# A graph-attention layer with routed experts on 8 cores: the first half's centring on GpSimd, one queue for the loads, and a new order of head and tail

## The chip, the cores and the metric

The kernel runs on the 8 cores of one Trainium2 chip; every core computes one of the 8 batch rows of x, with the same code and no exchange. The time of a run is that of the slowest core, in microseconds (us) on the device. A core has TensorE (PE), VectorE (DVE), ScalarE (ACT), GpSimd (POOL) and SyncE (SP), which run side by side and wait for each other by semaphores only; SBUF and PSUM are its memories, and 16 DMA engines move data to and from DRAM.

## The reference

Cut to what matters, for one batch row (x is 1024 x 128; `ln` is the layernorm without scale):

```
xn = ln(x)
q, k, v = xn @ Wq.T + bq, xn @ Wk.T + bk, xn @ Wv.T + bv        # 4 heads of 32
scores = clip(q @ k.T / sqrt(32), -10, 10)                      # per head, 1024 x 1024
scores = where(adj == 0, -10, scores)
attn = softmax(scores, over each chunk of 128 keys apart)
out = concat(sum over the 8 chunks of attn @ v) @ Wo.T + bo + xn
x1 = x + ln(out) * gamma + beta
x2 = ln(x1)
logits = x2 @ Wg + bg + bias                                    # 8 experts
combine = softmax over the two largest logits, 0 for the others
y = sum over e of combine[e] * (relu(x2 @ W1[e] + b1[e]) @ W2[e] + b2[e])
result = x1 + y
```

## The kernel before

The queries are worked in two halves of 512 (`c` or `qc`), the keys in eight chunks of 128 (`k`); the attention has G = 16 iterations, one for each half and chunk, and each treats two pairs of heads. In iteration i, PE makes the scores (L483), DVE clips them and applies the mask in the same operation (L885, by bounds made from adj at L873), ACT takes the exponential (L705), and two iterations later PE makes the sums over a chunk's keys (L493) and the context (L503), ACT the inverse of the sums by logarithm and exponential (L712, L718), DVE after three iterations multiplies them (`normalise`, L900), and POOL adds the chunk's context to the half's (`add_context`, L346). Float32 operands of PE are kept as an upper and a lower part, each exact for its fp32r format; making those is a good part of the work of ACT, DVE and POOL (L688, L853, L351, L353, L791, L428, L1085).

Behind a half's last chunk stand, in this order: `out_project` (PE, L515), `residual` (DVE, L905), `stats2` (L912, L916), 1/sqrt of the variance (POOL L323 and L325 for half 0, ACT L678 and L680 for half 1), `centre` (DVE, L924: subtract the mean, times gamma), `scale_and_add` (POOL, L332 and L336, half 0) or `norm2` (DVE, L935, half 1), `stats3` (L912), `norm3` (L944), `turn_x2` (PE transposes, L522), `copy_x2` (ACT, L726 and L727), the lower part of x2 (`lower_x2`, L953), `gates` (PE, L529) and `choose` (DVE, 13 small steps, L968 to L998, with one exponential by ACT, L731). Half 0 does this inside iterations 11 to 15 of half 1. The chosen weights are turned (`turn_comb`, L535), copied (L735, L738), and then each expert's weight of every token must be spread over 128 partitions: for experts 0 and 1 PE multiplies with a table `pick` that POOL makes (L614, L367), for experts 2 to 7 the weights go to DRAM and come back broadcast (SP, L300, L305).

The experts run as 16 steps n (8 experts for each half), `up` (PE, L598), `relu` (ACT, L783), `weighted` (DVE, L1077), upper and lower part of the hidden values (L791, L428), `down` (PE, L635, L638); `up` is two experts ahead of `down`. `x2_lo`, `relu`, `weighted`, `hid_hi`, `hid_lo`, `part_ctx` and `probs` are buffers in turns; `misc`, `pden`, `pctx0`, `pctx1` and the two `scores` are PSUM banks. The four `weight_parts` of W1 and then four of W2 are made by POOL from `w_raw`; a piece of W2 is loaded into `w_raw` when W1's parts at its place are done (`s_wp`).

The order on each engine is written out by hand: an engine executes its instructions in that order, and waits at each for the semaphores named. SP's queue issues x (two pieces), adj 0 to 3, W1, the parts of k that must go through DRAM into `stack_k`, adj 4, W2 pieces 0 and 1, the same for q, adj 5, W2 pieces 2 and 3, adj 6 and 7, b2. consts and rows are issued by ACT (L672, L673).

```
            for n in range(W_PIECES):
                weight_parts(n)
            for i in range(LAG_NORM + 1, G + LAG_NORM):
                if i == 13:
                    rstd_of(mv2[:, :, :], rstd2[:, :], s_mv2, 1, s_eps2, s_r2)
                if i == 14:
                    scale_and_add()
                add_context(i - LAG_NORM)
```

## Time and profile before

| what | us |
|---|---|
| median of 3 runs | 145.48 (145.36 to 145.81) |
| the profiled execution, its own time | 145.12 |
| span of the slowest core in it, core 1 | 143.3 |
| spans of cores 0 to 7 | 140.2, 143.3, 140.3, 141.2, 139.2, 142.7, 141.6, 139.4 |
| PE busy, core 1 | 124.6 (87%) |
| DVE busy | 113.3 (79%) |
| ACT busy | 102.0 (71%) |
| POOL busy | 81.2 (57%) |

A span goes from a core's first to its last instruction; the rest of the run's time lies around it. The shares of busy time are means over stages with different limits, so they are read stage by stage. In the chain of work that ended last, PE has 39% of the span, DVE 24%, ACT 10%, DMA 9%. A row of the timeline has start, duration, engine, line and operation of one instruction or of several equal ones in a row (x8), with the tiles it writes and reads, and in brackets the engine's idle time before it and what ended that.

### The profile page before, as it was taken

What the parts mean: (1) busy time and instruction counts of PE and PEld (TensorE: products, weight loads), DVE (VectorE), ACT (ScalarE), POOL (GpSimd) and SP (SyncE); (2) the same over time, 40 slices, a digit from 0 to 9 for tenths busy, and PEclk for the clock granted to TensorE, in tenths of its full rate; (3) what the DMA queues carried; (4) which work ended last, traced back from release to release, by engine and by line L of the source; (5) the groups of instructions that cost most, each with busy time, mean ns of one, the idle gap of its engine ahead of it and who ended that gap; (6) DMA issues with size and microseconds to landing.
All of it is one profiled execution on the core that took longest, in us unless ns stands there. A gap on an engine that the chain in (4) does not pass through costs nothing.

```text
span 143.3 us, 2124 instructions; the slowest of 8 cores (139.2 to 143.3 us)
## 1 busy us (share of the span) xinstructions
PE 124.6 (87%) x664; PEld 72.5 (51%) x664; DVE 113.3 (79%) x220; ACT 102.0 (71%) x166; POOL 81.2 (57%) x79
## 2 busy tenths in 40 slices
PE   5959969989989798996686898958999999999991
PEld 5946617323323232531122444736878667688860
DVE  1268699999997999999999756779946438499990
ACT  3036456899979596895498657598888389778841
POOL 7300499940993794935670633649769733464380
PEclk9999999999999999999999999999999999999999
DMA  4879926548399800000000000176000006930002
GB/s 82 167 164 369 362 113 212 132 115 295 63 234 304 311 8 0 2 0 0 5 0 0 0 0 2 29 186 233 0 2 0 0 5 50 345 122 0 2 0 73
DMA packets 6555, 14.29 MB, mean 100 GB/s; under 512 B 752, under 2 KB 1408, under 8 KB 6416
## 3 DMA queue, kind: packets, MB, share of 16 engines
q1 hardware_dynamic: 6256, 13.68, 32.2%
q10 hardware_dynamic: 288, 0.48, 1.8%
q8 instruction: 5, 0.08, 0.2%
q14 instruction: 6, 0.05, 0.2%
HBM read 12.55 MB, written 1.61 MB: 99 GB/s over the span
## 4 chain that ended last, share of the span: by engine, by line
PE 39%; DVE 24%; issue 14%; ACT 10%; DMA 9%; DVEq 2%; ACTq 0%
DVE clipped L885 12%; PE scores L598 11%; DMA spread<-comb_rows_dram 4%; DMA xall<-in_x 4%; PE pden L493 4%; PE scores L483 3%; PE pctx L635 3%; ACT rden L718 3%; PE pden L635 3%; PE pctx L503 2%; DVE st L912 2%; PE pden L638 2%; PE pctx L638 2%; DVEq L78 1%; PE scores L463 1%
## 5 line engine op out<-in xcount | busy, mean ns | idle before, releaser
L705 ACT ACTIVATE probs<-clipped 128x1024 f32<-128x1024 f32 x32 | 33.7, 1054 | 11.4 <-DVE clipped L885 11.3
L428 POOL TENSOR_TENSOR hid_lo<-weighted,hid_hi 128x512 fp32r<-128x512 f32 x23 | 30.0, 1324 | 17.7 <-ACT hid_hi L791 17.7
L885 DVE SCALAR_TENSOR_TENSOR clipped<-scores,adj 128x1024 f32<-128x1024 f32 x32 | 37.7, 1210 | 0.6 <-PE scores L483 0.6
L346 POOL TENSOR_TENSOR ctxs<-ctxs,part_ctx 128x512 f32<-128x512 f32 x14 | 19.1, 1368 | 20.9 <-DVE part_ctx L900 20.7
L483 PE MATMUL scores<-stack_q,stack_k 128*128 128x512 f32 x64 | 21.4, 433 | 7.4 <-DVE clipped L885 7.1
L483 PEld LDWEIGHTS scores<-stack_q,stack_k 128*128 128x128 f32 x64 | 10.1, 188 | 23.4 <-DVE clipped L885 18.9
L791 ACT ACTIVATE hid_hi<-weighted 128x512 fp32r<-128x512 f32 x32 | 18.4, 633 | 0.9 <-DVE weighted L1077 0.8
L1077 DVE TENSOR_TENSOR weighted<-scores,spread 128x512 f32<-128x512 f32 x24 | 15.2, 679 | 4.2 <-ACT scores L783 3.5
L783 ACT ACTIVATE scores<-scores,consts 128x512 f32<-128x512 f32 x24 | 14.9, 661 | 3.1 <-PE scores L598 3.1
L493 PE MATMUL pden<-probs,ones 128*32 128x512 f32 x128 | 17.0, 604 | 0.0
L503 PE MATMUL pctx<-probs,v 128*32 128x512 f32 x128 | 16.7, 593 | 0.0
L598 PE MATMUL scores<-x_hi,w_hi 128*128 128x512 f32 x32 | 13.5, 422 | 2.3 <-DVE weighted L1077 2.3
L598 PE MATMUL scores<-x_lo,w_hi 128*128 128x512 f32 x32 | 12.6, 395 | 0.2 <-DVE x_lo L953 0.2
L598 PE MATMUL scores<-x_hi,w_lo 128*128 128x512 f32 x32 | 12.5, 392 | 0.0
L712 ACT ACTIVATE lnden<-pden 128x512 f32<-128x512 f32 x16 | 9.3, 583 | 3.0 <-PE pden L493 3.0
L353 POOL TENSOR_TENSOR w_lo<-w_raw,w_hi 128x512 fp32r<-128x512 f32 x8 | 10.9, 1365 | 0.7
L1085 DVE TENSOR_TENSOR hid_lo<-weighted,hid_hi 128x512 fp32r<-128x512 f32 x9 | 10.4, 1159 | 0.5 <-ACT hid_hi L791 0.5
L718 ACT ACTIVATE rden<-lnden 128x512 f32<-128x512 f32 x16 | 9.9, 622 | 0.1
L900 DVE TENSOR_TENSOR part_ctx<-pctx,rden 128x512 f32<-128x512 f32 x14 | 9.4, 679 | 0.0
L503 PEld LDWEIGHTS pctx<-probs,v 128*32 128x32 f32 x128 | 4.1, 110 | 9.9 <-issue 8.7
L598 PEld LDWEIGHTS scores<-x_hi,w_hi 128*128 128x128 f32 x32 | 6.0, 188 | 5.9 <-DVE weighted L1077 3.5
L873 DVE TENSOR_SCALAR adj<-adj 128x1024 f32<-128x1024 int32 x8 | 7.8, 969 | 1.0 <-DMA adj<-in_adj 1.0
(162 smaller groups left out, 200.7 us busy)
## 6 DMA issues: line engine op xcount, KB each, us to landing
adj<-in_adj SPq DMA_DIRECT2D x8, 512.0 KB, 10.4
spread<-comb_rows_dram SPq DMA_DIRECT2D x12, 256.0 KB, 6.7
w_raw<-in_w SPq DMA_DIRECT2D x1, 1024.0 KB, 13.4
stack_k<-qk_parts SPq DMA_DIRECT2D x4, 256.0 KB, 4.8
w_raw<-in_w SPq DMA_DIRECT2D x4, 256.0 KB, 7.0
stack_q<-qk_parts SPq DMA_DIRECT2D x4, 256.0 KB, 5.5
xall<-in_x SPq DMA_DIRECT2D x2, 256.0 KB, 6.5
out_dram<-lnden SPq DMA_DIRECT2D x4, 128.0 KB, 3.7
```

What stands on the lines that cost most here:

```text
L346: pool.tensor_tensor(ctxs[qc][:, :], ctxs[qc][:, :], part_ctx[g % 2][:, :], ALU.add).then_inc(s_add, 1)
L428: pool.tensor_tensor(hid[n % HIDS][1][:, k, :], act_m[n % HIDS][:, k, :], hid[n % HIDS][0][:, k, :].bitcast(F32), ALU.subtract).then_inc(( ...
L483: q = pe.matmul(sc[pair][:, i, :], stack[1][:, h, P * k:P * (k + 1)], stack[0][:, h, QC * qc:QC * (qc + 1)], start=True, stop=True)
L493: q = pe.matmul(pden[DH * h:DH * (h + 1), :], ones[:, :], probs[g % 3][:, h, :], start=True, stop=True)
L503: q = pe.matmul(pctx[g % 2][DH * h:DH * (h + 1), :], v[:, k, DH * h:DH * (h + 1)], probs[g % 3][:, h, :], start=True, stop=True)
L598: q = pe.matmul(sc[n % 2][:, k, :], w[:, e, cols], x[:, :], start=(at == 0), stop=(at == 2))
L705: act.activation(probs[g % 3][:, heads, :], clipped[g % 2][:, heads, :], ACT.Exp, scale=CLIP / HALF)\
L718: act.activation(rden[g % 2][:, :], lnden[g % 2][:, :], ACT.Exp, scale=-1.0).then_inc(s_R, 1)
L783: act.activation(relu_of(n, k), sc[n % 2][:, k, :], ACT.Relu, bias=b1[:, e * HC + k:e * HC + k + 1]).then_inc(s_relu, 1)
L791: act.activation(hid[n % HIDS][0][:, k, :], act_m[n % HIDS][:, k, :], ACT.Copy).then_inc(s_hh, 1)
L885: dve.scalar_tensor_tensor(out=clipped[g % 2][:, heads, :], in0=sc[pair][:, :, :], scalar=-HALF, in1=bound[:, qc, k, :].unsqueeze(1).to_br ...
L1077: dve.tensor_tensor(act_m[n % HIDS][:, k, :], relu_of(n, k), weight, ALU.mult)\
```

## The change

- **SP's queue** issues all loads: x, consts, adj 0 and 1, rows, adj 2 and 3, W1, adj 4, k's parts and stack, adj 5, q's parts and stack, adj 6 and 7, then the four pieces of W2 and b2. ACT issues none. Of the spread weights of half 0, those of expert 2 come last.
- **Head.** The transposes of x wait for two tiles at a time. DVE makes the first clip before the last stack copy of k, and the lower part of k after the second clip; ACT makes its upper part after the first exponential. The query scale, the mask bounds (still on VectorE), the order of the two clip operations and the exponential's scale change sign together; no instruction is added by it.
- **Norm of half 0.** out_project(0) stands before sums and context in iteration 11, residual and statistics on DVE in 11 and not 12. `centre(0)` on DVE goes; POOL subtracts the mean (`shift_and_scale(0)`), and after the next add_context multiplies with gamma and with 1/sqrt of the variance and adds x (`first_x1`).
- **POOL.** W2's parts are made in iterations 7 to 10 (4 to 7 before), `pick` after the second-to-last add_context, b2's parts at the end.
- **Tail.** The lower part of x2 reads PSUM; the gates of half 0 get a bank of their own; all 13 steps of choose(0) stand before normalise(14); normalise(15) stands behind the first `weighted`; residual, centring and norms of half 1 stand one expert later. PE spreads experts 0, 2 and 1 of half 0 (expert 2 into `misc`), and expert 2's relu goes to SBUF. ACT's order follows.

On POOL, in iterations 11 to 14 of the attention, where `ctxs1` is the context of the second half, `res` the first half's residual and `mv2` its mean and variance; before:

```order
L353 TENSOR_TENSOR b2_lo<-b2_raw,b2_hi 16x128
L367 TENSOR_TENSOR pick<-ident 16x1024
L346 TENSOR_TENSOR ctxs1<-ctxs1,part_ctx1 128x512
L323 TENSOR_SCALAR mv2<-mv2 128x4
L325 TENSOR_TENSOR rstd2<-mv2,neghalf 128x4
L346 TENSOR_TENSOR ctxs1<-ctxs1,part_ctx0 128x512
L332 TENSOR_TENSOR res<-res,rstd2 128x512
L336 TENSOR_TENSOR xall<-xall,res 128x512
L346 TENSOR_TENSOR ctxs1<-ctxs1,part_ctx1 128x512
```

and now:

```order
L362 TENSOR_TENSOR ctxs1<-ctxs1,part_ctx1 128x512
L327 TENSOR_SCALAR mv2<-mv2 128x4
L329 TENSOR_TENSOR rstd2<-mv2,neghalf 128x4
L336 TENSOR_TENSOR res<-res,mv2 128x512
L362 TENSOR_TENSOR ctxs1<-ctxs1,part_ctx0 128x512
L340 TENSOR_TENSOR res<-res,rows 128x512
L344 TENSOR_TENSOR res<-res,rstd2 128x512
L352 TENSOR_TENSOR xall<-xall,res 128x512
L362 TENSOR_TENSOR ctxs1<-ctxs1,part_ctx1 128x512
```

The two operations for the variance and the two of before on `res` and `xall` keep their places between the adds of `ctxs1`; a subtraction of `mv2` and a product with `rows` are new among them, and b2's parts and `pick` have left this place.

On DVE, from the last but two normalises to the first weighting; `logit` and the steps to `comb2` are the choice of half 0, `rden` the inverse sums; before:

```order
L900 TENSOR_TENSOR part_ctx0<-pctx0,rden0 128x512
L900 TENSOR_TENSOR part_ctx1<-pctx1,rden1 128x512
L953 TENSOR_TENSOR x2_lo0<-x2s,x2_hi0 128x512
L968 TENSOR_TENSOR logit<-misc,gate_bias 128x32
...
L979 TENSOR_TENSOR chosen<-misc,top 128x32
L900 TENSOR_TENSOR part_ctx0<-pctx0,rden0 128x512
L981 TENSOR_REDUCE misc<-misc 128x32
L984 SCALAR_TENSOR_TENSOR misc<-misc,chosen 128x32
...
L998 TENSOR_TENSOR comb2<-comb2 128x4x8
L900 TENSOR_TENSOR part_ctx1<-pctx1,rden1 128x512
L1077 TENSOR_TENSOR weighted0<-relu0,pctx0 128x512 x2
```

and now:

```order
L930 TENSOR_TENSOR part_ctx1<-pctx1,rden1 128x512
L982 TENSOR_TENSOR x2_lo0<-misc,x2_hi0 128x512
L999 TENSOR_TENSOR logit<-scores1,gate_bias 128x32
...
L1010 TENSOR_TENSOR chosen<-misc,top 128x32
L1012 TENSOR_REDUCE misc<-misc 128x32
L1015 SCALAR_TENSOR_TENSOR misc<-misc,chosen 128x32
...
L1029 TENSOR_TENSOR comb2<-comb2 128x4x8
L930 TENSOR_TENSOR part_ctx0<-pctx0,rden0 128x512
L1105 TENSOR_TENSOR weighted0<-relu0,pctx0 128x512 x2
L930 TENSOR_TENSOR part_ctx1<-pctx1,rden1 128x512
```

Both last normalises have moved back, one behind the choice and one behind the first `weighted`, and the first operation of the choice reads another bank.

The diff, with repeated and unchanged lines left out:

```diff
-RELU_IN_PSUM = (*range(2, E), *range(E + 2, NQ * E))
+RELU_IN_PSUM = (*range(3, E), *range(E + 2, NQ * E))
...
+W2_PARTS_AT = {7: 0, 8: 1, 9: 2, 10: 3}
...
-        weight_bank = ((pctx[0], pctx[1]), (pctx[1], misc))
+        weight_bank = ((pctx[0], pctx[1], misc), (pctx[1], misc))
+        gate_bank = (sc[1][:, 1, 0:TC * E], misc[:, 0:TC * E])
...
-            for i in range(4):
-                load_adj(i)
+            sp.dma_start(consts[:, :], t["consts"]).then_inc(s_consts, 16)
+            load_adj(0)
+            load_adj(1)
+            sp.dma_start(rows[:, :], t["rows"].partition_broadcast(P)).then_inc(s_rows, 16)
+            load_adj(2)
+            load_adj(3)
...
+            load_adj(4)
...
-            load_adj(4)
-            load_w2(0)
-            load_w2(1)
+            load_adj(5)
...
-            load_adj(5)
-            load_w2(2)
-            load_w2(3)
...
+            for i in range(W_PIECES):
+                load_w2(i)
...
                 sp.wait_ge(s_ck, 16 * (c + 1))
-                for e in range(SPREAD_PE, E):
+                for e in (*range(SPREAD_PE + 1, E), SPREAD_PE) if c == 0 else range(SPREAD_PE, E):
                     if c == 1:
...
-            def scale_and_add():
+            def shift_and_scale(i):
...
-                pool.wait_ge(s_ctr, 1)
-                pool.wait_ge(s_r2, 1)
-                pool.tensor_tensor(block, block, rstd2[:, :].unsqueeze(2).to_broadcast([P, TC, D]), ALU.mult)\
-                    .then_inc(s_scaled, 1)
-                pool.wait_ge(s_scaled, 1)
+                if i == 0:
+                    pool.wait_ge(s_mv2, 1)
+                    q = pool.tensor_tensor(block, block, mv2[:, :, 0:1].to_broadcast([P, TC, D]), ALU.subtract)
+                elif i == 1:
+                    pool.wait_ge(s_scaled, 1)
+                    pool.wait_ge(s_rows, 16)
+                    q = pool.tensor_tensor(block, block, row(R_GAMMA).unsqueeze(1).to_broadcast([P, TC, D]), ALU.mult)
+                else:
+                    pool.wait_ge(s_scaled, 2)
+                    pool.wait_ge(s_r2, 1)
+                    q = pool.tensor_tensor(block, block, rstd2[:, :].unsqueeze(2).to_broadcast([P, TC, D]), ALU.mult)
+                q.then_inc(s_scaled, 1)
...
+            def first_x1():
...
+                block = res[:, :, :]
+                pool.wait_ge(s_scaled, 3)
...
+                add_context(i - LAG_NORM)
+                if i == 12:
+                    rstd_of(mv2[:, :, :], rstd2[:, :], s_mv2, 1, s_eps2, s_r2)
+                    shift_and_scale(0)
...
-                    rstd_of(mv2[:, :, :], rstd2[:, :], s_mv2, 1, s_eps2, s_r2)
-                if i == 14:
-                    scale_and_add()
-                add_context(i - LAG_NORM)
-                if 4 <= i < 4 + W_PIECES:
-                    weight_parts(W_PIECES + i - 4)
-                if i == 11:
-                    pool.wait_ge(s_b2, 16)
-                    into_parts(b2_raw[:, :], [part[:, :] for part in b2], 2 * W_PIECES)
+                    shift_and_scale(1)
+                    shift_and_scale(2)
+                    first_x1()
+                if i in W2_PARTS_AT:
+                    weight_parts(W_PIECES + W2_PARTS_AT[i])
+                if i == 17:
...
+            pool.wait_ge(s_b2, 16)
+            into_parts(b2_raw[:, :], [part[:, :] for part in b2], 2 * W_PIECES)
...
 
-                pe.wait_ge(s_xn, c + 1)
                 for n in range(TC):
+                    if n % 2 == 0:
+                        pe.wait_ge(s_xn, 2 * c + n // 2 + 1)
                     q = pe.transpose((misc, pden)[c][:, P * n:P * (n + 1)], xn[:, TC * c + n, :], ident[:, :])
...
                 pe.wait_ge(s_x2, c + 1)
+                if c == 1:
+                    pe.wait_ge(s_m, HC * 3)
                 for n in range(TC):
...
                 pe.wait_ge(s_x2h, c + 1)
+                if c == 0:
+                    pe.wait_ge(s_c, 2 * G)
                 for n in range(TC):
-                    q = pe.matmul(misc[:, E * n:E * (n + 1)], x2s[:, P * n:P * (n + 1)], wg, start=True, stop=True)
+                    q = pe.matmul(gate_bank[c][:, E * n:E * (n + 1)], x2s[:, P * n:P * (n + 1)], wg, start=True, stop=True)
                 q.then_inc(s_g, 1)
...
                     project(0, 1, misc)
+                if i == 11:
+                    out_project(0)
                 if LAG_PV <= i <= G:
...
                     context(i - LAG_PV)
-                if i == 11:
-                    out_project(0)
                 if i == 15:
...
-                        pe.wait_ge(s_wp, 18)
+                        pe.wait_ge(s_wp, 2 * W_PIECES)
...
+                if n == 1:
+                    pe.wait_ge(s_top, 2)
...
                         pe.wait_ge(s_pick, 1)
-                    pe.wait_ge(s_pc, G - 1 + e)
+                    if e < 2:
+                        pe.wait_ge(s_pc, G - 1 + e)
+                    else:
+                        pe.wait_ge(s_cr, 1)
                 elif e == 0:
...
                     if c == 0:
+                        pe.wait_ge(s_wp, 2 * (2 * W_PIECES + 1))
                         pe.wait_ge(s_m, HC)
...
-            up(1)
+            up(1, (0,))
...
-            up(2, (0,))
-            for e in range(SPREAD_PE):
-                spread_weight(0, e)
-            up(2, (1,))
+            up(1, (1,))
+            spread_weight(0, 0)
+            spread_weight(0, 2)
+            up(2)
+            spread_weight(0, 1)
...
+            copy_stack(1, 2)
+            for i in range(G):
+                if i == 15:
+                    rstd_of(mv3[:, :, :], rstd3[:, :], s_mv3, 1, s_eps3, s_r3)
+                exp(i, 0)
+                if i == 0:
+                    upper_part(1, 1, pctx[0], 3)
+                if i == 1:
+                    copy_v(0, pctx[1], 4)
+                if i >= LAG_LN:
+                    ln_sums(i - LAG_LN)
+                if i == 15:
+                    one_over_sums(i - LAG_INV)
+                exp(i, 1)
+                if i == 1:
+                    copy_v(1, pctx[0], 5)
+                if i == 2:
+                    upper_part(0, 1, misc, 6)
+                if LAG_INV <= i < 15:
+                    one_over_sums(i - LAG_INV)
+            copy_x2(0)
+            ln_sums(G - 2)
+            one_over_sums(G - 2)
+            exp_difference(0)
...
+            ln_sums(G - 1)
+            one_over_sums(G - 1)
...
                                           ALU.subtract, ALU.mult)
-                q.then_inc(s_xn, 1)
+                    if n % 2 == 1:
+                        q.then_inc(s_xn, 1)
 
...
-                dve.scalar_tensor_tensor(out=clipped[g % 2][:, heads, :], in0=sc[pair][:, :, :], scalar=-HALF,
+                dve.scalar_tensor_tensor(out=clipped[g % 2][:, heads, :], in0=sc[pair][:, :, :], scalar=HALF,
...
-                                         op0=ALU.max, op1=ALU.min).then_inc(s_c, 1)
+                                         op0=ALU.min, op1=ALU.max).then_inc(s_c, 1)
...
-            def centre(c):
...
-                dve.wait_ge(s_mv2, c + 1)
+            def centre():
...
+                dve.wait_ge(s_mv2, 2)
...
-                    tile = (res, attn_out)[c][:, n, :]
+                    tile = attn_out[:, n, :]
...
-                dve.wait_ge(s_ctr, 2)
+                dve.wait_ge(s_ctr, 1)
...
                 upper, lower = x2p[0]
-                dve.wait_ge(s_x2s, 1)
                 dve.wait_ge(s_x2h, 1)
-                dve.tensor_tensor(lower[:, :], x2s[:, :], upper[:, :].bitcast(F32), ALU.subtract).then_inc(s_x2l, 1)
+                dve.tensor_tensor(lower[:, :], misc[:, :], upper[:, :].bitcast(F32), ALU.subtract).then_inc(s_x2l, 1)
 
...
                 if i < 2:
+                    if c == 0 and i == 1:
+                        dve.wait_ge(s_x2l, 1)
                     dve.wait_ge(s_g, c + 1)
                     dve.wait_ge(s_gb, 1)
-                    q = dve.tensor_tensor((logit[:, :, :], logit_bank)[i], misc[:, 0:TC * E].rearrange("p (n e) -> p n e", n=TC),
+                    q = dve.tensor_tensor((logit[:, :, :], logit_bank)[i], gate_bank[c].rearrange("p (n e) -> p n e", n=TC),
                                           gate_bias[:, :].unsqueeze(1).to_broadcast([P, TC, E]), ALU.add)
...
             copy_stack(0, 3)
-            copy_stack(1, 3)
             for i in range(G):
...
                 if i == 0:
-                    lower_part(1, 1, pctx[0], 3)
+                    copy_stack(1, 3)
                 if i == 3:
...
                 clip(i, 1)
+                if i == 0:
+                    lower_part(1, 1, pctx[0], 3)
                 if i >= LAG_NORM:
...
                     make_bound(1 + BOUND_AT.index(i))
-                if i == 12:
+                if i == 11:
                     residual(0)
                     stats2(0)
-                if i == 13:
-                    centre(0)
                 if i == 14:
...
             lower_x2()
-            for step in range(BEFORE_EXP):
+            for step in range(TOP_STEPS):
                 choose(0, step)
             normalise(G - 2)
-            for step in range(BEFORE_EXP, TOP_STEPS):
-                choose(0, step)
-            normalise(G - 1)
 
...
                 c, e = divmod(n, E)
-                if e < SPREAD_PE:
+                by_pe = e < len(weight_bank[c])
+                if by_pe:
                     weight = weight_bank[c][e][:, :]
...
                 if k == 0:
-                    if e < SPREAD_PE:
-                        dve.wait_ge(s_cb, SPREAD_PE * c + e + 1)
+                    if by_pe:
+                        dve.wait_ge(s_cb, ((1, 3, 2), (4, 5))[c][e])
                     else:
...
                 if n == 0:
+                    normalise(G - 1)
+                if n == 1:
                     residual(1)
                     stats2(1)
-                if n == 1:
-                    centre(1)
                 if n == 2:
+                    centre()
+                if n == 3:
                     norm2()
                     stats3(1)
-                if n == 3:
+                if n == 4:
                     norm3(1)
```

## Rows read from the trace of the kernel before

**Rows 1.** Cores: span and mean granted TensorE clock of the slowest and fastest.
```profile
core 1: 143.3 us, clock 0.998
...
core 4: 139.2 us, clock 0.987
```

**Rows 2.** Windows, core 1: start:end, length, busy time (instructions) per engine, PEclk, DMA.
```profile
66.00:79.00 13.00, 8.75 (x56) 2.79 (x60) 12.96 (x26) 9.59 (x15) 6.41 (x7) 1.00 0.00 1
...
100.20:134.30 34.10, 33.92 (x151) 26.22 (x152) 24.03 (x47) 27.56 (x51) 20.27 (x17) 1.00 0.21 55
```

**Rows 3.** Timeline, core 1: start, duration, engine, line, operation [idle before, releaser].
```profile
6.07 0.87 DVE L833 BATCH_NORM_STATS2 st<-xall 128x6 f32<-128x128 f32 x4 [4.78 <-DMA xall<-in_x]
...
8.03 1.12 DVE L845 TENSOR_SCALAR xn<-xall,mv,rstd 128x128 f32<-128x128 f32 x4 [0.67 <-ACT rstd L680]
...
9.20 0.33 PE L444 MATMUL misc<-ident,xn 128*128 128x128 f32 x1 [0.87 <-DVE xn L845]
...
29.35 0.35 SPq L259 DMA_DIRECT2D adj<-in_adj  x1
...
31.15 0.73 PE L483 MATMUL scores<-stack_q,stack_k 128*128 128x512 f32 x2
```

**Rows 4.** Windows, core 1, of the head: columns as in rows 2.
```profile
0.00:5.00 5.00, 3.36 (x15) 3.36 (x16) 0.40 (x9) 1.28 (x1) 3.29 (x13) 1.00 0.59 104
0.00:6.00 6.00, 4.36 (x20) 4.36 (x21) 0.40 (x9) 1.28 (x1) 3.29 (x13) 1.00 0.65 126
```

**Rows 5.** Timeline of VectorE, core 1: two of the eight mask bounds.
```profile
46.54 0.69 DVE L873 TENSOR_SCALAR adj<-adj 128x1024 f32<-128x1024 int32 x1 [1.03 <-DMA adj<-in_adj]
...
52.87 1.37 DVE L873 TENSOR_SCALAR adj<-adj 128x1024 f32<-128x1024 int32 x1
```

**Rows 6.** Timeline, core 1, around the first half's norm.
```profile
57.18 1.68 POOL L346 TENSOR_TENSOR ctxs<-ctxs,part_ctx 128x512 f32<-128x512 f32 x1 [1.80 <-DVE part_ctx L900]
...
63.10 0.68 DVE L900 TENSOR_TENSOR part_ctx<-pctx,rden 128x512 f32<-128x512 f32 x1
...
65.79 0.24 POOL L323 TENSOR_SCALAR mv<-mv 128x4 f32<-128x4 f32 x1 [0.63 <-DVE mv L916]
66.11 1.05 POOL L325 TENSOR_TENSOR rstd<-mv,neghalf 128x4 f32<-128x4 f32 x1
...
68.46 2.16 DVE L924 SCALAR_TENSOR_TENSOR res<-res,mv,rows 128x128 f32<-128x128 f32 x4
...
70.70 1.04 POOL L332 TENSOR_TENSOR res<-res,rstd 128x512 f32<-128x512 f32 x1 [0.75 <-DVE res L924]
...
71.82 1.29 POOL L336 TENSOR_TENSOR xall<-xall,res 128x512 f32<-128x512 f32 x1
...
73.41 0.85 DVE L912 BATCH_NORM_STATS2 st<-xall 128x6 f32<-128x128 f32 x4
```

**Rows 7.** Timeline, core 1: pick table, then the way to the experts.
```profile
59.61 1.88 POOL L367 TENSOR_TENSOR pick<-ident 16x1024 fp32r<-16x1024 f32 x1
...
80.11 1.76 DVE L953 TENSOR_TENSOR x_lo<-x2s,x_hi 128x512 fp32r<-128x512 f32 x1 [0.97 <-ACT x_hi L727]
...
85.66 0.20 DVE L984 SCALAR_TENSOR_TENSOR misc<-misc,chosen 128x32 f32<-128x32 f32 x1 [1.62 <-ACT chosen L731]
...
88.84 1.28 DVE L1077 TENSOR_TENSOR weighted<-relu,pctx 128x512 f32<-128x512 f32 x2 [1.27 <-PE pctx L614]
...
90.57 0.47 PE L598 MATMUL scores<-x_hi,w_hi 128*128 128x512 f32 x1
...
96.63 0.50 PE L598 MATMUL scores<-x_hi,w_hi 128*128 128x512 f32 x1 [1.74 <-DVE weighted L1077]
...
100.19 0.50 PE L598 MATMUL scores<-x_hi,w_hi 128*128 128x512 f32 x1 [0.54 <-DVE weighted L1077]
```

**Rows 8.** Windows, core 4: columns as in rows 2.
```profile
68.00:70.00 2.00, 0.85 (x3) 0.42 (x4) 2.00 (x3) 1.27 (x2) 1.92 (x2) 1.00 0.00 0
...
71.00:74.00 3.00, 3.00 (x17) 0.48 (x9) 2.97 (x12) 2.40 (x6) 0.78 (x1) 0.50 0.00 0
```

42 lines of the change are left out of this document (8 added, 34 removed).

## The prediction

> **What bounds the kernel now.** I began with the spans and clocks of the cores: core 1 is the slowest, 143.3 us, core 4 the fastest with 139.2 [rows 1]. The profiled run took 145.12 us, so 1.82 us lie around core 1's span; the median of the runs shown is 145.48, 0.36 above the profiled one. My sum is made on core 1 against 145.12, and 0.36 is added at the end. Then I cut core 1's span into stages and compared busy times in each [rows 2]. From 66 to 79 us DVE works 12.96 of 13.00, while PE works 8.75: DVE is the bound of the second half's softmax, in which the first half's norm is made. From 100.20 to 134.30 PE works 33.92 of 34.10, DVE 24.03: the experts' matmuls are the bound, and the work in that stretch is the same after the change. So the question is what the change does to the moment when up(5), the sixth expert's first matmul, starts; before it is at 100.19 [rows 7]. Whatever is saved ahead of it counts fully, and nothing behind it does.
>
> **Head: the loads.** The first statistics start at 6.07, waiting for x, and the first transpose at 9.20 [rows 3]. Until 6.00 the DMA engines moved 126 GB/s x 6.00 = 756 KB, until 5.00 104 x 5.00 = 520 KB [rows 4]. x's first piece has 262 KB; consts (276 KB, on ScalarE's queue) ran beside it, and the other 220 KB is x's second piece and what is in flight. After the change consts is queued on SP behind both pieces of x, so x's first piece needs 262 + 220 = 482 KB, which was moved at about 4.7. That is **-1.3 us**, an estimate from the rate of the same stretch. Its bounds are -0.6 (half of consts' bytes still come first, since the engines take turns) and -2.0. Consts then lands near 8, and its first use is behind the transposes, at 9.20 - 1.3 + 0.3; I take it as just hidden. If it is late, that is within the lower bound. Waiting for two tiles in place of four lets the first transposes start beside the last two DVE steps, which take 1.12 us for all four [rows 3]; half of it is 0.56, and since the last transpose still needs the last tile I take **-0.25** (0 to -0.5).
> The adjacency loads and rows move behind or between, but bounds are made on DVE in the same order, and the exchange of negation, min and max changes no instruction's shape: 0. The lower part of k is made after the second clip, some 1.2 us later. The queue saw k's stack landed at 29.35, and PE used it at 31.15 [rows 3], so 1.8 of slack falls to 0.6; with a faster head the slack goes with it. It costs nothing, at worst 1 us.
>
> **Middle: the loads of the bounds.** DVE waited 1.03 us for the sixth adjacency piece at 46.54 [rows 5]. The two W2 pieces that stood ahead of it now come last, so this goes: -1.03. But POOL now makes W2's parts beside bounds that DVE makes in i = 7 to 10. A bound took 0.69 at 46.54 and 1.37 at 52.87 beside such work [rows 5]: +0.15 to +0.7 for it, I take +0.15. Net **-0.9** (-0.3 to -1.1).
>
> **Centring of the first half.** out_project(0) goes ahead of sums and context in i = 11, where it must wait for POOL's add, which ran from 57.18 for 1.68 us, to 58.86 [rows 6]. Behind PE's wait are sums and context, DVE has its clips of the same step to cover it, and residual and statistics one step earlier are the same work: 0. If that cover is gone, it costs PE the 1.2 us that the sums and the context of one head pair wait. Centring by DVE (2.16 us at 68.46) goes away. The normalise that started at 63.10 had residual and statistics behind it and now has them in front, so it ends near 65.5. From there POOL's chain is, in queue order: add 1.29, epsilon 0.24, power 1.05, subtract 1.04, add 1.29, times gamma 1.2, times rstd 1.04, add x 1.29, and about 0.07 between each two, together **9.0 us**, so the third statistics (those of x after the attention) can start at 74.6; before they started at 73.41 [rows 6]. The subtraction and the gamma product are not in the trace; I bound each from 1.04 (the scaling at 70.70) to 1.29 (the add at 71.82), or 1.68 if DVE is in its way. DVE reached them at 73.41 with 2.16 us of centring; by my order of its new queue it reaches them at 71.4 and waits 3.2 us, and PE runs dry behind it, since the last chunk's clips stand behind these statistics on DVE. So what DVE saves it waits off, and the end of this stage is 1.2 us later (0 to +3).
>
> **The route to the experts.** Between 80 and 101 us some things are faster and some later [rows 7]. Faster: the lower part of x2 read PSUM at about 0.68 us, as the same shape of DVE operation with one PSUM operand at 63.10 did [rows 6], in place of 1.76 at 80.11. The 13 steps of the choice no longer wait 1.62 us at 85.66, nor is a normalise between them: with the chain above they begin at 82.45, take 2.95 us (ten of some 0.19, three over wide tiles of 0.43, and the exponential's 0.2 on ACT from step to step) and are done at 85.4; before, six steps of 0.2 still stood behind 85.66. The waits of 1.74 us at 96.63 and 0.54 at 100.19 are for weights spread by DMA, which for expert 2 now come from PE. Later: the second-to-last normalise and POOL's add behind it come after the choice (the add ends at 87.4), and POOL now makes the pick table behind that, 1.88 us, as at 59.61: 89.4. Every spread on PE waits for it, and so the first weighting starts at 90.0, not 88.84. The last normalise stands behind that and ends at 91.9, POOL's add at 93.3, and the second projection starts there. The fourth expert then starts 3.5 us later than the 90.57 of before, at 94.1. Behind it lie 9.62 us to up(5), of which 1.74 + 0.54 = 2.28 are waits that the late start uses up, and I take off 0.44 for PE work now ahead of it (one more spread and the second product of expert 2): 94.1 + 9.62 - 2.72 = 101.0. Against 100.19 that is **+0.85**, and it takes in the 1.2 us of the stage before (bounds -0.5, +2.5).
>
> **Sum.** -1.3 - 0.25 - 0.9 + 0.85 = -1.6 us. 145.12 - 1.6 = 143.5; with 0.36, **143.9**. Other cores have the same loads and chains; core 4 would go from 139.2 to about 137.6, so core 1 remains the slowest.
>
> **Where the skill speaks.** The head term rests on consts leaving the way of x. The Trainium skill, page "DMA: Bandwidth & Descriptors", section "Issuing engines are not separate DMA queues", says that queues of different issuers are served by the same engines and interleave, so a transfer on another queue is not out of the way. The rates agree: the 756 KB moved by 6.00 us are more than x has. By that rule consts does share with x before the change, but the adjacency pieces, which are next on SP, would also be interleaved with x by engines that are done with their share, before as after; the time would then be that of (a). For POOL's chain the page "GPSIMD Engine Reference", section "Specifications", says that GpSimd shares SBUF ports with VectorE when the latter has two SBUF inputs. A clip reads its scores from PSUM, so by it the chain is not slowed, and the chain would stay at 9.0 us; but a normalise has its second input in SBUF too and one in PSUM, and the 1.68 at 57.18 stands beside work that is not of the kind which the page names, so the trace bears the rule out only in part. With every operation at 1.68 the sum would be that of (d).
>
> **Rivals.** (a) The queue doesn't matter: whatever stands behind x in the queues fills the engines in the same way, and x lands at the same time. For it speaks that the bytes moved by 6.00 are three times the first piece, against it that consts' and x's bytes make up all of them. Then the -1.3 falls away and half of the -0.25: 143.9 + 1.4 = **145.3**. Chance .12. (b) The gain is larger: the head brings 2.0 and POOL's chain is as short as 8 us, each of its gaps nothing: 143.9 - 0.7 - 0.9 = **142.3**. Chance .15. (c) The clock. PE is idle in my order of the changed kernel for some 5 us, from about 72.5. On core 4 the granted clock was 1.00 until 70.00, then 0.50 from 71.00 to 74.00, after PE had worked 0.85 of 2.00 us between 68.00 and 70.00 [rows 8]; core 1 had it at 1.00 throughout. 0.50 is 1.2 GHz. With the longer pause it would come on all cores. 3 us at half clock cost 1.0 to 1.5 us of PE work where PE is behind, of which I expect about 1.1 on the path: **145.0**. Chance .15. (d) Slower: POOL's eight operations run at 1.68 (as at 57.18) and not at 1.29, because DVE's normalises and residuals fall beside them. The chain is then 9.0 + 6 x 0.4 = 11.4 us (the two of rstd stay), the third statistics start at 77, and x2, the choice and all of the experts follow 2.4 us later: 143.9 + 2.4 = **146.3**. It decides from a chain of some 10.6 us on: then the 1.6 us that the sum brings are gone. The row of 1.68 speaks for it; the other adds, all at 1.29 [rows 6], speak against it. Chance .13.
>
> **How the numbers follow.** Forecast 143.9 (.45), b .15, a .12, c .15, d .13. 0.3% of 145.48 is 0.44 us, about what a measurement can tell from no change: 145.04 to 145.92. The forecast with its own range (142.9 to 145.0) and b are faster by that; a and half of c are the same; half of c counts as faster; d is slower: faster .65, same .20, slower .15. The range leaves out d from 146.0 on and the low end of b: 141.9 to 146.0.
>
> **What would show it.** Right, if in the profile of the changed kernel the first statistics start at 4.0 to 5.5 us; no wait for adjacency near 46 us; a DVE gap of about 3 us in front of the third statistics, released by POOL's last addition of the chain; the first spread on PE released by the pick table; the fourth expert some 3.5 us later in the stage and no waits in front of experts 4 and 5. Wrong would be a first statistics at 6 us (a), PE's clock at 0.50 after the pause on core 1 (c), POOL operations of 1.6 us and more in the chain (d), or a wait that I didn't list: for rows on DVE's output bias near 14 us, for the stack of k near 30 us, or for W2's parts in front of the first down projection.

## The result, and the profile after

| | before | after |
|---|---|---|
| median | 145.64 us (4 runs, 145.36 to 146.44) | 150.03 us (4 runs, 149.94 to 151.01) |
| ratio | | 1.0307, 95% interval 1.0247 to 1.0367 |
| span of the slowest core | 143.3 (core 1) | 148.2 (core 2) |
| mean granted clock of the cores | 0.986 to 1.000 | 0.942 to 0.974 |

The change makes the kernel 3.1% slower; the forecast was 143.9 us. Every ratio here is of executions in the faster of two states that the chip shows, every median is of all executions, so the two need not agree in the last digits. The cores view already shows where to look: core 1 is the one that [rows 1] show with 143.3, and the granted clock of every core is below the lowest of before.

```profile
core 1: 145.1 us, clock 0.974
core 2: 148.2 us, clock 0.942
```

The page's strips of PE's busy time and of its granted clock, in 40 slices of the slowest core, show two stretches of a lower clock, each behind slices in which PE was half idle (5 and 3 tenths, then 4 and 4; a slice is 3.7 us):

```profile
PE   5989978989999953999944999979999999999991
...
PEclk9999999999999997589999556999999999999999
```

The windows of core 2, cut as [rows 2] are (length; busy time and instructions of PE, PEld, DVE, ACT, POOL; clock):

```profile
54.00:66.00 12.00, 8.20 (x42) 3.67 (x44) 6.91 (x16) 4.50 (x6) 5.69 (x6) 0.72 0.00 0
66.00:79.00 13.00, 9.87 (x72) 3.29 (x63) 10.02 (x18) 9.49 (x15) 9.63 (x9) 1.00 0.01 2
79.00:90.50 11.50, 10.48 (x46) 5.00 (x50) 7.47 (x22) 6.99 (x12) 3.65 (x3) 0.60 0.00 1
```

From 54 to 66 us no engine is the bound: PE works 8.20 of 12.00 us, and that at a mean clock of 0.72, DVE 6.91. From 66 to 79 DVE works 10.02 of 13.00, where [rows 2], of core 1, have 12.96. From 79 to 90.5 the clock is 0.60.

**The head**, core 1, for [rows 3]: the change first, then one row of the kernel before:

```profile
1.64 7.40 PE L565 MATMUL misc<-ident 128*128 128x128 f32 x38 [1.64 <-POOL ident L390]
4.03 0.87 DVE L862 BATCH_NORM_STATS2 st<-xall 128x6 f32<-128x128 f32 x4 [2.74 <-DMA xall<-in_x]
...
8.88 0.60 PE L464 MATMUL misc<-ident,xn 128*128 128x128 f32 x4
...
15.88 0.70 PE L503 MATMUL scores<-stack_q,stack_k 128*128 128x512 f32 x2
...
16.69 1.23 DVE L915 SCALAR_TENSOR_TENSOR clipped<-scores,adj 128x1024 f32<-128x1024 f32 x1
```

```profile
16.25 0.70 PE L483 MATMUL scores<-stack_q,stack_k 128*128 128x512 f32 x2
```

The first statistics start at 4.03, not 6.07. But PE makes 19 matmuls of the identity ahead of its first transpose, as before (x38 in the row), and they run until 9.04: the transposes start at 8.88, against 9.20 in [rows 3], and the first scores at 15.88, against 16.25. That is 0.37 us gained, where the prediction had 1.55. The first clip starts at 16.69, against 18.54 before, 1.85 us earlier, but most of that only comes from its new place ahead of the last stack copy: the ninth clip (iteration 4) starts at 32.59, against 32.96, again 0.37. On core 2, the slowest, the first scores gain 0.38 us (15.15 against 15.53), although the first statistics gain only 0.06 there (4.35 against 4.41); on cores 0, 4 and 7 the scores start 0.05 to 0.28 us later than before.

**The middle**, core 2, the place of the loss (timeline rows, columns as in [rows 3]):

```profile
47.40 0.62 POOL L367 TENSOR_SCALAR w_hi<-w_raw 128x512 fp32r<-128x512 f32 x1 [1.62 <-DMA w_raw<-in_w]
...
50.62 1.07 POOL L367 TENSOR_SCALAR w_hi<-w_raw 128x512 fp32r<-128x512 f32 x1
...
54.27 1.06 POOL L367 TENSOR_SCALAR w_hi<-w_raw 128x512 fp32r<-128x512 f32 x1
...
56.64 1.27 POOL L362 TENSOR_TENSOR ctxs<-ctxs,part_ctx 128x512 f32<-128x512 f32 x1
...
57.88 0.62 POOL L367 TENSOR_SCALAR w_hi<-w_raw 128x512 fp32r<-128x512 f32 x1
...
58.06 2.05 PE L535 MATMUL misc<-consts,ctxs 128*128 128x128 f32 x8 [3.80 <-POOL ctxs L362]
...
60.03 1.94 PE L513 MATMUL pden<-probs,ones 128*32 128x512 f32 x8
60.14 0.69 DVE L935 TENSOR_TENSOR res<-misc,xn 128x512 f32<-128x512 f32 x1 [2.43 <-PE misc L535]
...
64.75 2.36 DVE L915 SCALAR_TENSOR_TENSOR clipped<-scores,adj 128x1024 f32<-128x1024 f32 x2 [2.59 <-PE scores L503]
```

GpSimd starts W2's parts at 47.40, when W2 has landed, and then works without a gap; the second, third and fourth pair start at 50.62, 54.27 and 57.88. `add_context(7)`, which out_project(0) waits for, stands behind the third pair and runs from 56.64 to 57.9. PE has had nothing to do for 3.80 us and starts at 58.06. What it then does takes twice its time: out_project 2.05 us, the sums 1.94, where 1.06 is the time at the full clock (the same line at 1.06 stands in the filled run below). DVE has waited 2.43 and then 2.59 us. The pause differs by core, 1.87 us (core 5) to 5.04 us (core 3).

How the lead of core 1 is lost can be read from its clips. The 17th, the first of iteration 8, starts at 45.28, against 47.15 before: the wait of 1.03 us for adjacency is gone, and 1.87 us are gained. The 25th, the first of iteration 12, starts at 63.15, against 60.83. Within these four iterations 4.2 us are lost.

**The centring**, core 2, for [rows 6]:

```profile
67.78 1.30 POOL L362 TENSOR_TENSOR ctxs<-ctxs,part_ctx 128x512 f32<-128x512 f32 x1 [7.92 <-DVE part_ctx L930]
...
70.50 1.05 POOL L336 TENSOR_TENSOR res<-res,mv 128x512 f32<-128x512 f32 x1
...
72.75 1.30 POOL L340 TENSOR_TENSOR res<-res,rows 128x512 f32<-128x512 f32 x1
...
75.25 1.27 POOL L352 TENSOR_TENSOR xall<-xall,res 128x512 f32<-128x512 f32 x1
...
76.55 0.87 DVE L942 BATCH_NORM_STATS2 st<-xall 128x6 f32<-128x128 f32 x4 [2.90 <-POOL xall L352]
...
80.02 0.66 PE L544 MATMUL misc<-ident,x 128*128 128x128 f32 x4 [4.15 <-DVE x L974]
```

The chain of GpSimd from 67.78 to 76.52 takes 8.7 us (predicted 9.0), the two new operations 1.05 and 1.30 us; DVE waits 2.90 us for its end (predicted 3.2), and PE stands still for 4.15 us in front of turn_x2(0). Behind that pause the clock is low again.

**The way to the experts**, core 1, for [rows 7]; the last row is up(5), from which the sum of the prediction counts:

```profile
81.59 0.69 DVE L982 TENSOR_TENSOR x_lo<-misc,x_hi 128x512 fp32r<-128x512 f32 x1 [0.90 <-ACT x_hi L755]
...
85.46 0.20 DVE L1015 SCALAR_TENSOR_TENSOR misc<-misc,chosen 128x32 f32<-128x32 f32 x1
...
88.69 1.88 POOL L383 TENSOR_TENSOR pick<-ident 16x1024 fp32r<-16x1024 f32 x1
...
90.67 0.46 PE L643 MATMUL pctx<-combT,pick 16*128 16x512 f32 x1 [1.67 <-issue]
...
91.17 1.28 DVE L1105 TENSOR_TENSOR weighted<-relu,pctx 128x512 f32<-128x512 f32 x2 [3.80 <-PE pctx L643]
...
94.55 1.13 PE L535 MATMUL pden<-consts,ctxs 128*128 128x128 f32 x8 [0.95 <-POOL ctxs L362]
...
102.31 0.39 PE L624 MATMUL scores<-x_hi,w_hi 128*128 128x512 f32 x1
```

The lower part of x2 takes 0.69 us, step 8 of the choice waits for nothing, the pick table ends at 90.57, the first spread starts at 90.67 and the first weighting at 91.17, the second projection at 94.55, which is the order of events that was predicted. One wait was not: the first step of the choice starts at 83.65, after 1.37 us of waiting for the gates. up(5) starts at 102.31, against 100.19 before, 2.1 us later; by the whole sum of the prediction it would have been 1.6 us earlier.

### The profile page after: what moved, and what is told of

Its sections match the earlier page's. It is cut to its first block, busy times and chain, and to the rows that moved or that the text cites. A ratio compares the mean times of both kernels' runs of the same rounds, so it can differ in the third digit from the quotient of the medians.

```text
span 148.2 us, 2127 instructions; the slowest of 8 cores (144.8 to 148.2 us)
## 1 busy us (share of the span) xinstructions
PE 130.9 (88%) x665; PEld 76.4 (52%) x665; DVE 110.3 (74%) x216; ACT 102.1 (69%) x166; POOL 84.0 (57%) x81
## 4 chain that ended last, share of the span: by engine, by line
PE 48%; DMA 16%; POOL 13%; DVE 9%; issue 6%; ACT 3%; SPq 2%; DVEq 1%; ACTq 0%; POOLq 0%
PE scores L624 14%; DMA w_raw<-in_w 7%; PE pctx L665 5%; PE misc L565 4%; POOL ctxs L362 4%; DVE clipped L915 3%; PE pden L513 3%; PE pctx L523 3%; DMA stack_k<-qk_parts 3%; DMA qk_parts<-q_hi 3%; POOL w_lo L369 3%; PE pden L665 3%; DMA qk_parts<-k_lo 3%; PE pctx L668 2%; POOL w_hi L367 2%
## 5 line engine op out<-in xcount | busy, mean ns | idle before, releaser
L523 PE MATMUL pctx<-probs,v 128*32 128x512 f32 x128 | 19.3, 676 | 0.0
L513 PE MATMUL pden<-probs,ones 128*32 128x512 f32 x128 | 19.1, 671 | 0.0
L786 ACT ACTIVATE scores<-scores,consts 128x512 f32<-128x512 f32 x22 | 13.6, 661 | 3.2 <-PE scores L624 3.2
L1105 DVE TENSOR_TENSOR weighted<-scores,spread 128x512 f32<-128x512 f32 x22 | 13.9, 678 | 1.8 <-DMA spread<-comb_rows_dram 1.8
L624 PE MATMUL scores<-x_hi,w_lo 128*128 128x512 f32 x32 | 13.0, 405 | 0.0
L1105 DVE TENSOR_TENSOR weighted<-relu,pctx 128x512 f32<-128x512 f32 x6 | 3.9, 683 | 8.3 <-PE pctx L643 8.3
L565 PE MATMUL misc<-ident 128*128 128x128 f32 x38 | 6.7, 358 | 1.6 <-POOL ident L390 1.6
```

Of the source, the lines that this page charges most:

```text
L513: q = pe.matmul(pden[DH * h:DH * (h + 1), :], ones[:, :], probs[g % 3][:, h, :], start=True, stop=True)
L523: q = pe.matmul(pctx[g % 2][DH * h:DH * (h + 1), :], v[:, k, DH * h:DH * (h + 1)], probs[g % 3][:, h, :], start=True, stop=True)
L624: q = pe.matmul(sc[n % 2][:, k, :], w[:, e, cols], x[:, :], start=(at == 0), stop=(at == 2))
L786: act.activation(relu_of(n, k), sc[n % 2][:, k, :], ACT.Relu, bias=b1[:, e * HC + k:e * HC + k + 1]).then_inc(s_relu, 1)
L1105: dve.tensor_tensor(act_m[n % HIDS][:, k, :], relu_of(n, k), weight, ALU.mult)\
```

## The experiments

Ratios are to the kernel before, measured on the same chip beside each run; medians of different groups of runs are not compared, since the kernel before itself had medians of 145.9 to 146.7 in them.

### One part undone at a time

**e1_order.** out_project(0) behind the sums and the context again.

```diff
-                if i == 11:
-                    out_project(0)
                 if LAG_PV <= i <= G:
...
+                if i == 11:
+                    out_project(0)
```

> The changed kernel with one step undone: out_project(0) stands behind sums(9) and context(9) in iteration 11 again, as in the kernel before. Theory A (TensorE stops in front of out_project(0) because GpSimd, kept busy by W2's parts, finishes add_context(7) late): TensorE does the 2 us of sums and context while it would wait, so its pause of 3.8 us on core 2 falls to about 2, and the stretch at half clock behind it gets shorter or goes; 148.0 us, 2 less than 150.03. Theory B (the loss is GpSimd's longer chain of centring in iterations 12 and 13): 150.0, since that chain starts as late as before.

Measured: 148.09 us, ratio 1.0133 (1.0065 to 1.0201), as theory A had it. The pause is under 2 us on every core, 1.96 on core 2, where the sums behind it still ran at half the clock:

```profile
58.85 1.13 PE L535 MATMUL misc<-consts,ctxs 128*128 128x128 f32 x8 [1.96 <-POOL ctxs L362]
...
61.26 1.94 PE L513 MATMUL pden<-probs,ones 128*32 128x512 f32 x8
```

**e2_parts**, W2's last two pieces of parts behind add_context(7):

```diff
-W2_PARTS_AT = {7: 0, 8: 1, 9: 2, 10: 3}
+W2_PARTS_AT = {7: 0, 8: 1, 10: 2, 11: 3}
```

> The changed kernel with the third and fourth piece of W2's parts one iteration later on GpSimd (iterations 7, 8, 10 and 11), so that add_context(6) and add_context(7) stand in front of them. Theory A: add_context(7) ends some 2.5 to 3.5 us earlier, the pause of 3.8 us in front of out_project(0) falls below 1 us, TensorE's clock stays at 1.00 there, and the time falls by 3 to 4 us, to 146.0 to 147.0. Theory B: the pause goes but the chain of the centring still sets the third statistics; 149 to 150.

Measured: 148.65 us, ratio 1.0146 (1.0084 to 1.0208), not the 146 to 147 of theory A. The pause fell to 1.87 us on core 5, and to no less than 1.68 on any core, not below 1: even a GpSimd that is free keeps PE waiting, since out_project(0) now stands ahead of PE's other work. The sums behind the pause still took 1.94 us on core 5, at half clock. Its PE timeline, then that of core 2, where the pause was 1.68 us and the sums took 1.07, and a window of core 5 behind the pause for the pick table, with a clock of 0.50:

```profile
56.89 1.47 PE L535 MATMUL misc<-consts,ctxs 128*128 128x128 f32 x8 [1.87 <-POOL ctxs L362]
58.28 1.94 PE L513 MATMUL pden<-probs,ones 128*32 128x512 f32 x8
```

```profile
56.78 1.13 PE L535 MATMUL misc<-consts,ctxs 128*128 128x128 f32 x8 [1.68 <-POOL ctxs L362]
57.84 1.07 PE L513 MATMUL pden<-probs,ones 128*32 128x512 f32 x8
```

```profile
92.00:94.00 2.00, 1.35 (x4) 0.66 (x4) 1.12 (x3) 1.73 (x4) 1.59 (x3) 0.50 0.90 89
```

**e4_centre**, the centring back on DVE, in the kernel's old place (rstd at 13, scaling and x at 14):

```diff
-                if i == 12:
+                if i == 13:
                     rstd_of(mv2[:, :, :], rstd2[:, :], s_mv2, 1, s_eps2, s_r2)
-                    shift_and_scale(0)
...
+                if i == 13:
+                    centre(0)
```

> The changed kernel with the first half's centring back on VectorE in iteration 13, and rstd, scaling and the addition of x on GpSimd in iterations 13 and 14, as in the kernel before; nothing else undone. Theory B: the wait of 2.9 us in front of the third statistics goes down to below 1, TensorE's pause of 4.15 us in front of turn_x2(0) to about 2, and the half clock behind it goes: 147.5 or less. Theory A: VectorE has 2.16 us more to do and gains it back only in part, 149.5 to 150.5.

Measured: 148.82 us, ratio 1.0147 (1.0044 to 1.025). In its profile DVE no longer waits in front of the third statistics, the pause in front of turn_x2(0) is 1.33 us on core 2 and the clock behind it 1.00, all as theory B had it, but the time is not the 147.5 us or less that it gave: the first pause is still 3.78 us there, and the work behind it at half clock. **e6_pick**, the pick table in iteration 11, where GpSimd waits:

```diff
-                if i == 17:
+                if i == 11:
                     pick_rows()
```

> The changed kernel with the pick table made in iteration 11 and nothing else (no fill). Theory D: expert 0's first weighting some 1.5 us earlier, and the pause in front of the first spread goes, with the half clock that follows it on cores 5 to 7; 1.5 to 2.5 us below 150.0, 147.5 to 148.5. If only the first two pauses mattered: within 0.5 us of 150.0.

Measured: 148.05 us, ratio 1.0119 (1.0068 to 1.0169); in its profile the pause in front of the first spread is gone on every core. Four different single steps give 1.6 to 1.9% each by the point values. Together they would be over 6%, more than all that was lost; so they seem to share a cause, which the next runs test, and neither of theories A and B has it alone.

### The shared cause: the clock

**e3_fill.** Matmuls whose result nobody reads, in the three pauses; every wait stays.

```diff
+            def fill(bank, count):
+                for i in range(count):
+                    pe.matmul(bank[:, 0:P], ident[:, :], ident[:, :], start=True, stop=True)
...
+                    fill(misc, 14)          # out_project(0), ahead of the wait for the adds
...
+                    fill(misc, 18)          # turn_x2(0), ahead of the wait for x2
...
+                        fill(pctx[0], 8)    # spread_weight(0, 0), ahead of the wait for pick
```

> The changed kernel with matmuls of ident with ident, whose results nobody reads, in TensorE's three pauses: 14 ahead of the wait of out_project(0), 18 ahead of that of turn_x2(0), 8 ahead of the wait for the pick table. No wait is shorter by it. Theory C (the pauses cost mainly through the clock that falls to 0.50 behind them): granted clock 1.00 throughout, 3 us or more are gained, 147.0 or less. If instead the waits themselves cost: within 0.5 us of 150.0.

Measured: 146.48 us, ratio 1.002 (0.9982 to 1.0058): of the 3.1% that the change costs, 2.9 are gone, with no wait removed from the order. Core 2's windows, and the fill with out_project(0) behind it:

```profile
54.00:66.00 12.00, 12.00 (x94) 6.95 (x94) 10.71 (x19) 8.31 (x12) 5.72 (x6) 1.00 0.01 1
...
79.00:90.50 11.50, 11.04 (x68) 6.94 (x64) 5.98 (x18) 7.85 (x15) 4.99 (x4) 1.00 0.06 19
```

```profile
54.45 3.29 PE L529 MATMUL misc<-ident 128*128 128x128 f32 x28
57.57 1.06 PE L540 MATMUL misc<-consts,ctxs 128*128 128x128 f32 x8
...
61.55 1.06 PE L513 MATMUL pden<-probs,ones 128*32 128x512 f32 x8
```

The clock is 1.00 on core 2 in both windows where it had been 0.72 and 0.60, and out_project(0) takes 1.06 us, not 2.05. (The rows of these float32 matmuls count two for each: x28 are the 14.) It still starts at 57.57, since it waits for the same add.

**e12_fill_first.** The first of the three fills alone.

```diff
+                    fill(misc, 14)          # out_project(0) only
```

> The changed kernel with the 14 unread matmuls ahead of out_project(0)'s wait alone; the other two pauses stay empty. Theory C, by the half-clock stretch of 58 to 64 us on core 2, in which some 6 us of matmuls take twice the time of the full clock: the third statistics 2 to 3 us earlier, the stretch of half clock behind turn_x2(0) stays, and the time is 148.0, half of what all three fills gave (3.5). If the first pause has no part in it: 150.

Measured: 149.04 us, ratio 1.0216 (1.0167 to 1.0265): 0.9% of the 2.9 that the three gave, and not the half that I expected. From 54 to 66 us the clock is now 1.00 on every core; behind the second pause it falls, on core 3 to 0.50 for all of the window below, on the other cores to 0.75 to 0.86 over the same window (columns as above):

```profile
54.00:66.00 12.00, 11.97 (x90) 7.11 (x94) 10.57 (x19) 8.28 (x12) 6.80 (x8) 1.00 0.00 0
...
76.00:88.00 12.00, 11.26 (x46) 5.44 (x50) 7.19 (x21) 6.55 (x12) 3.47 (x3) 0.50 0.01 2
```

**e10_before_fill.** The control: fill in the kernel before, where its PE waits for clips anyway.

```diff
+                if i in (13, 14):
+                    pe.wait_ge(s_res, 1)
+                    for n in range(4):
+                        pe.matmul(misc[:, 0:P], ident[:, :], ident[:, :], start=True, stop=True)
```

> The kernel before with 4 unread matmuls at the start of iterations 13 and of 14 each, where its TensorE waits for VectorE's clips anyway and the clock falls to 0.50 behind it on some cores. Control for theory C: the half clock goes there too, but VectorE is the bound in that stretch, so the time is that of the kernel before, ratio 0.997 to 1.003. If fill helps for another reason, it would gain here as well, 0.99.

Measured: 146.66 us, ratio 1.0057 (1.0023 to 1.0091). Core 2 from 72 to 78 us, first of the kernel before, then with the fill:

```profile
72.00:78.00 6.00, 5.70 (x36) 1.26 (x28) 5.14 (x14) 5.37 (x11) 2.16 (x2) 0.73 0.00 0
```

```profile
72.00:78.00 6.00, 4.39 (x32) 1.14 (x24) 5.97 (x17) 4.18 (x7) 3.62 (x3) 1.00 0.00 0
```

The clock went from 0.73 to 1.00 and nothing was gained; it even cost some 0.6%, more than the 0.3% that I had allowed. Fill is no gain by itself. A low clock costs where PE's work is waited for, and in the kernel before it was not, since DVE is the bound there [rows 2].

### What is left when the clock is held

**e7_fill_pick** has the fill in the first two pauses, none in the third, and the pick table in iteration 11 (both edits as above).

> The changed kernel with unread matmuls in TensorE's first two pauses (14 and 18, as in the filled run before), none in the third, and GpSimd's pick table made in iteration 11, where GpSimd is idle, not in 17. Theory D (with the clock held, what is left of the loss is the tail, where the first spread waits for the pick table): the first spread comes some 1.5 us earlier than in the filled run, the pause goes, and the time is 1.0 to 1.5 us below that run's 146.5. Rival: expert 0 is then waiting for something else (relu of expert 1, the copy of the turned weights): within 0.4 us of 146.5.

Measured: 145.20 us, ratio 0.9877 (0.9769 to 0.9985): against the 1.002 of e3_fill 1.4% better by the point values (the ends of the intervals, 0.9985 and 0.9982, just overlap), and just faster than the kernel before. In e3_fill the table still stood in the way; core 5:

```profile
85.69 0.19 DVE L1039 TENSOR_TENSOR comb<-comb 128x32 f32<-128x32 f32 x1
...
87.81 1.88 POOL L383 TENSOR_TENSOR pick<-ident 16x1024 fp32r<-16x1024 f32 x1
...
90.08 0.49 PE L653 MATMUL pctx<-combT,pick 16*128 16x512 f32 x1
...
90.61 1.28 DVE L1115 TENSOR_TENSOR weighted<-relu,pctx 128x512 f32<-128x512 f32 x2 [4.12 <-PE pctx L653]
```

The weights are there at 85.88, the table at 89.69, and the first weighting waits 4.12 us.

**e8_fill_pick_parts** adds W2's later parts, as in e2_parts; **e9_all_centre** adds to that the centring on DVE, as in e4_centre.

> The last kernel (fill in two pauses, pick table in iteration 11) and with it W2's last two pieces in iterations 10 and 11. Theory A: out_project(0) starts 1 to 1.5 us earlier, and so does everything behind it up to the experts: 0.8 to 1.2 us below the run without. Rival: the start of the chain of the centring is set by VectorE's clips, not by out_project: no difference.

> The same (fill, early pick table, W2's parts later) with the first half's centring back on VectorE and rstd, scaling and x on GpSimd in iterations 13 and 14. Theory: with the clock held, GpSimd's chain of 8 operations costs VectorE the wait in front of the third statistics, about 2.9 us, against 2.16 us of centring; the centring on VectorE gives 0 to 0.8 us. Rival: placed in iteration 13 as before, rstd starts later than in iteration 12 and it is the same or 0.5 us worse.

Measured: 144.30 us, ratio 0.9834 (0.9746 to 0.9922), and 144.69 us, 0.989 (0.9827 to 0.9953). The intervals of e7, e8 and e9 overlap: with the clock held, neither W2's place nor the centring's engine makes a difference that these runs can tell.

**e11_best** has e8's edits and out_project(0) behind the sums again; **e13_no_fill** the same without any fill.

> The best combination so far (fill in the first two pauses, pick table in iteration 11, W2's last two pieces in iterations 10 and 11), and out_project(0) behind sums(9) and context(9) again. Theory A: there is 2 us of work to do in the pause, so everything behind comes another 0.5 to 1 us earlier; ratio to the kernel before 0.975 to 0.985. If the combination has nothing left to gain there: 0.983, as without.

> The changed kernel with the three moves and no fill: pick table in iteration 11, W2's last two pieces in iterations 10 and 11, out_project(0) behind sums(9) and context(9). If the pauses that these three take away are all that brings the clock down: 144.8, as with the fill, ratio 0.991. If the pause in front of turn_x2(0), which none of them touches (GpSimd's chain of the centring), still brings it down behind itself: 1 to 2 us more, 146 to 147, ratio 1.000 to 1.007.

Measured: 144.83 us, ratio 0.9907 (0.9874 to 0.994), and 145.69 us, 0.9973 (0.9929 to 1.0017). The move of out_project(0) gives the filled kernel nothing: 0.9907 is above both of its expectations (0.975 to 0.985, or 0.983), and its interval overlaps that of e8. Three moves alone, which take no work out, bring the change from 1.0307 to no measurable difference from the kernel before. By the point values 0.7% remain to the filled one. The pause in front of turn_x2(0) is still 4.3 us on every core and may be the reason, but the intervals overlap, so this is not shown. The page's strip of the clock of e13_no_fill shows one dip where there were two:

```profile
PEclk9999999999999999999995569999999999999999
```

### The head and the loads

**e5_head** is the kernel before with the changed head only; **e14_head_adj** also has the sixth adjacency piece ahead of W2.

```diff
+            sp.dma_start(consts[:, :], t["consts"]).then_inc(s_consts, 16)
             load_adj(0)
             load_adj(1)
+            sp.dma_start(rows[:, :], t["rows"].partition_broadcast(P)).then_inc(s_rows, 16)
...
             load_adj(4)
+            load_adj(5)            # e14_head_adj only; taken from behind q's stack
             load_w2(0)
```

> The kernel before with the changed head alone: consts and rows on SP's queue behind x and behind the second adjacency piece, transposes that wait for two tiles, the order of the first two iterations; W1, W2 and everything from iteration 2 on as before. My prediction's step for the head (-1.3 for x, -0.25 for the transposes): first clip some 1.6 us earlier and the time 1.5 us below that of the kernel before, ratio 0.990. Rival: the first clip comes earlier, but the loads behind the head (stack of k, sixth adjacency piece) don't, and take it back: ratio 0.995 to 1.000.

> The kernel before with the changed head, as in the earlier run that was slower than the kernel before (1.0138), and the sixth adjacency piece moved ahead of W2's first two pieces and of q's parts in SP's queue. Theory E (the head's 2 us are lost in the wait of VectorE for the sixth adjacency piece, 2.94 us on core 3, and in the half clock that follows that pause): the wait goes, the gain of the head reaches the end, ratio 0.990. Rival (the loads are late as a whole, and W2's pieces now wait in its place and stop GpSimd): 1.000 or more.

Measured: 148.06 us, ratio 1.0138 (1.0034 to 1.0242), and 147.84 us, 1.0114 (1.0042 to 1.0186). Both are slower than the kernel before, and not faster by 1% as I expected, although their first clip comes earlier (on core 3 of e5_head at 16.59, in the kernel before at 18.71). What they wait for, first DVE of e5_head on core 3, then PE of e14_head_adj on core 1 (the view of waits: us in total, times, longest):

```profile
DVE adj L877 <- DMA adj<-in_adj: 2.9, 1, 2.9
```

```profile
PE scores L488 <- DMA stack_q<-qk_parts: 4.3, 1, 4.3
```

In e5_head DVE waits 2.9 us for the sixth piece, and has its bound at 47.97, where core 3 of the kernel before has it at 46.03: the piece comes later, not only the head earlier. With that piece moved up, PE waits 4.3 us for q's stack. So the gain of the head is lost at one or the other load, my rival holds, and theory E is wrong; why the loads come later is open. In the changed kernel, where W2 is loaded last, no core waits for either of the two loads, so this loss is not part of its 3.1%.

**e15_k_lo** is the changed kernel with the lower part of k ahead of the second clip again; **e16_fill_k_lo** the same move in e8_fill_pick_parts.

```diff
                     copy_stack(1, 3)
+                    lower_part(1, 1, pctx[0], 3)
...
-                if i == 0:
-                    lower_part(1, 1, pctx[0], 3)
```

> The changed kernel with the lower part of k ahead of the second clip and not behind it; nothing else. Theory F (in the middle, the chain of loads behind the lower part of k sets when W2 lands, and W2 sets when GpSimd is through with add_context(7)): k's stack, q's parts and W2 land about 1 us earlier, GpSimd is through 1 us earlier, the pause in front of out_project(0) gets shorter by up to 1 us; 148.5 to 149.5, ratio 1.020 to 1.025. Rival: the second clip, 0.7 us later, delays ScalarE and everything behind it as much as is gained: ratio 1.030.

> The filled kernel with the early pick table and W2's last parts later (ratio 0.983 to the kernel before in its run), with the same move of the lower part of k. Theory F: with the clock held and W2's parts behind the add, the loads set less; 0 to 0.5 us better, ratio 0.980 to 0.990. If it is worse than 0.990, the move costs the clips more than it gives the loads.

Measured: 150.80 us, ratio 1.0248 (1.0191 to 1.0305, from two executions only), and 144.86 us, 0.9836 (0.9761 to 0.991). The first ratio is at the edge of what theory F gave (1.020 to 1.025), but neither can be told from the kernel without the move (1.0307 and 0.9834). SP's queue on core 2, first changed kernel, then e15_k_lo, speaks against theory F:

```profile
20.99 4.15 SPq L272 DMA_DIRECT2D stack_k<-qk_parts  x4
```

```profile
21.61 2.91 SPq L272 DMA_DIRECT2D stack_k<-qk_parts  x4
```

k's stack is issued at 20.99 and at 21.61: the earlier lower part did not bring it forward. What sets the landing of the loads in the middle stays open.

## Why the prediction was wrong

- **The head** was right in sign only. x came 2.04 us earlier on core 1 (predicted 1.3), so rival (a), that the queue doesn't matter, is out for that core; on core 2 it came 0.06 us earlier. But the term took the transposes to follow x at once, and PE was still in its 19 matmuls of the identity, so 0.37 us of the 1.55 reached the scores. That the first clip gained 1.85 us, near the forecast, is luck: it had changed its place.
- **The wait for adjacency** went, as predicted: -0.9 us were forecast, and the 17th clip gained 1.5 beyond the head's 0.37.
- **The step that failed** is the one on out_project(0) and W2's parts, costed as "0" and "+0.15". Two things were wrong in it, and e1_order and e2_parts show one each. The cover: I set DVE's clips against PE's wait for add_context(7), but what had covered it was PE's own sums and context (57.22 to 59.07 on core 1 of the kernel before), now behind the wait. The add ended at 57.56 on core 1, even earlier than the 58.86 of before, but PE had been idle since 54.73. And GpSimd's queue: the 58.86 is from a trace in which W2's parts had been done by 52.4. In the changed kernel an add and a pair of parts take 3.6 us (54.27 to 57.88 on core 2), as long as DVE's iteration with a bound in it, so GpSimd did not make up its late start at 47.40. I had named the price of a lost cover, 1.2 us; the pause was 3.80 us on core 2, and e1_order and e2_parts each take about half of it away.
- **The clock** was rival (c), with a chance of .15 and a price of 1.1 us. e3_fill gives it 2.9% of the time, some 4.2 us. I put it only behind the pause at 72.5 us; there are up to three pauses, in front of out_project(0), of turn_x2(0) and of the first spread, and behind each the work at 0.50 is on the path. It is not the whole miss: with the clock held, e3_fill is at 1.002, where the forecast was 0.989.
- **GpSimd's chain of the centring** came out as worked out (8.7 against 9.0 us, DVE's wait 2.90 against 3.2), and rival (d), operations at 1.68, is out: they took 1.04 to 1.30. The Trainium skill, "GPSIMD Engine Reference", section "Specifications", names contention with VectorE instructions in a two-port mode, which the prediction left out, or with two SBUF inputs; DVE's clips and normalises beside this chain have one input in PSUM and are not of that kind, and the trace agrees here. The adds of 1.67 and 1.68 us on core 2 (44.11 and 37.79) stand beside a mask bound of DVE, which reads and writes SBUF, as the 1.68 of [rows 6] does; no bound is left at the time of the chain.
- **The tail** was right in most of its steps: 0.69 for the lower part of x2, no wait in the middle of the choice, the pick table as the new wait. The 1.37 us for the gates in front of the first step were missing. Behind the second projection PE has no wait on core 1 up to up(5), so the waits of 1.74 and 0.54 us [rows 7] did go; from the first weighting to PE's last matmul it took 142.03 - 91.17 = 50.86 us, before 140.26 - 88.84 = 51.42. That the late pick table costs 1.2 us was in the sum; e7_fill_pick shows 1.4% against e3_fill, 2 us, part of which is also the third fill that it leaves out.

The net of -1.6 us rested on a cover that the new order had taken away, on a gain of the head that did not reach PE's scores, and on a clock that was priced for one pause of three.

## What to carry to other kernels

When work is moved on an engine that executes in order, take every instruction behind it as moved too, and work its queue out again from the landing of its loads; an end time that is read from the old trace is no longer a fact, and it has to be set against the time at which the engine that waits for it now arrives. When a load comes earlier, look what else stands ahead of its first use. A pause of TensorE has two prices, its own length and the half clock behind it, and the second may be the larger: look whether the work that follows is waited for. If single undo steps together give more than the whole loss, look for the cause that they share, and test that by itself, here by filling the pauses.

## What the runs showed of the hardware

A pause of 1.87 us in front of out_project(0) was followed by a granted clock of 0.50, that is 1.2 GHz, on core 5 of e2_parts, while the pause of 1.68 us at the same place on core 2 was not (sums of 1.94 against 1.07 us). The length of the pause alone does not decide it: in e1_order the sums behind a pause of 1.96 us took 1.94 us on core 2, and behind one of 1.95 us on core 1 they took 1.07 us, with the clock at 1.00 throughout. Unread matmuls kept it at 1.00, 2.4 GHz, and cost 0.6% where there was nothing to win. I had not expected that 2.9% of the time could hang on this.
